# A key tile's sums directly behind its weighted values, one ring of PSUM banks before the attention, and a new placing of all steps

## The chip, the cores and the metric

The kernel runs on one core of one Trainium2 chip. The metric is the device time of one execution in microseconds (us), median of several runs. A profiled execution gives, beside its own time, a span (first to last instruction of the program) and the start and length of every instruction on each engine: PE (matrix multiplies; PEld is its loading of weights), DVE, ACT and POOL (elementwise work and reductions), SP (issues transfers). All of them run side by side and wait for each other through semaphores.

## The reference

Two layers over 4 sequences of 1024 positions and 128 features, in float32. Each layer is a mixing part and a part of experts, and each part ends in a residual sum and a layer norm.

```python
x = _layernorm(x + _L0_attn_ref(x, L0_attn_W0, ...))      # two recurrent (minGRU) layers
x = _layernorm(x + _L0_ffn_ref(x, L0_ffn_wg, ...))        # 8 experts, the best 2 of each position, silu
x = _layernorm(x + _L1_attn_ref(x, L1_attn_Wq, ...))      # attention with gates, below
x = _layernorm(x + _L1_ffn_ref(x, L1_ffn_gate_w, ...))    # 8 experts, the best 2 of each position, relu

# _L1_attn_ref: 8 query heads of 32 features, 2 key/value heads, 4 query heads to a key head
scores = jnp.einsum('bkgsd,bktd->bkgst', qg4, k) / jnp.sqrt(jnp.asarray(D, q.dtype))
attn = jax.nn.softmax(scores, axis=-1)
out = jnp.einsum('bkgst,bktd->bkgsd', attn, v)
out = out * jax.nn.silu(gate)
return out @ Wo
```

## The kernel before

**Attention.** For a sequence `b` the attention is cut into 4 groups (a key head and a half of the queries), and a group into 8 key tiles of 128 keys: 32 key tiles to a sequence, 128 in all. One key tile of four query heads takes these steps:

- `scores` (line 792), four on PE, one for each head `j`: 128 keys by 512 queries into one PSUM bank. ACT takes the exponential of each (line 1010) into `prob`. The scores own two banks, 5 and 6, so the score after next waits until ACT has read its bank.
- `values` (line 805): the weighted values, four matmuls each 32 columns of the array wide, side by side, into bank 2. The profile shows a step as x8, since each multiply has two passes.
- `sums` (line 816): the denominators, the same with a matrix of twos in place of the values, into bank 3. Both wait until all four exponentials of the tile are there.

```python
for j in range(G):
    mm = pe.matmul(ps[j * HD:(j + 1) * HD, OB], val[:, b % 2, t, g * HD:(g + 1) * HD],
                   prob[n % NP][:, j], start=t == 0, stop=t == NT - 1)
```

So that no exponential overflows, each query's largest score is subtracted. It is found ahead in `max` steps, 128 to a sequence: the scores once more with queries on partitions (PE, line 776), then a DVE reduction of the bank (line 1353). When the 32 of a group are done, `row` gathers them: DVE combines them (line 1360, `mneg`), PE turns them (line 782), DVE copies them and ACT's queue moves them to be one more row of the queries; the group's scores wait for that.

`take_out` divides a finished group by its denominators (ACT line 1019, DVE lines 1376 to 1383), and `project_out` (line 826) multiplies with the output weights.

**Side steps.** Everything else of the network is laid between the key tiles: recurrences (`gate`, `hidden`, `state`), norms (`norm_turn`, `norm_apply`, `norm_back`), routing (`logits`, `choose`, `ranks`), experts (`up` line 719, `down` line 730), the projections (`qkv`) and the turning of heads (`turn_heads`, whose copies on ACT are lines 991 to 1001). The side work of the next sequence runs beside the attention of this one, as does the second expert layer of the one before. Ahead of the first key tile there is a stretch of about 220 us without attention, in which the first sequence is made ready with experts in a dense form; behind the last there is a stretch of about 72 us.

**What sets the order.** `program()` gives every step a place, a number on a scale on which one key tile is 1 long, and sorts by it. Each engine then works its own instructions in that order. `KEY` holds the places within a tile: scores of tile k at k-0.43, k-0.11, k+0.13 and k+0.33, its values at k+1.06 and its sums at k+1.55. The key maxima stand at four to a tile, `KEY["ahead"]` tiles early. `AT`, `SECOND`, `FIRST` and `LAST` hold a start and a stop for each kind of side step. `LATER` and `LAGS` shift steps on single engines.

**PSUM banks.** Eight banks of 128x512 floats. `banks` entries in the same list set which banks side steps, maxima and scores take; a step takes the bank of its ring that was claimed longest ago and waits for that bank's reader. Before the attention the side steps have banks 2 to 7 and the maxima 0 and 1, and from place -18.7 the side steps 4 to 7 and the maxima 0 to 3. In the attention both share 0, 1, 4 and 7.

Of the kernel before, what the change touches and what calls it, by code (L numbers as in the profile page):

```python
# [187 lines left out]
def tile_range(c):  # L188
# [2 lines left out]

KEY = dict(score=(-0.43, -0.11, 0.13, 0.33), values=(0.06,), sums=(0.55,), max=(-0.02,),
           take=(0.46, 1.04, 0.67, 1.66, 2.02), row=(-1.39, -1.14), ahead=(2.25,))


def attention():

    out = []  # L200
    for kk in range(KT * BATCH):
        b, k = divmod(kk, KT)
        out += [(kk + KEY["score"][j], ("scores", b, k, j)) for j in range(G)]
        out += [(kk + 1 + KEY[name][0], (name, b, k)) for name in ("values", "sums")]
    ahead = NT + KEY["ahead"][0] - KEY["max"][0]
    out += [(n / G - ahead, ("max", *divmod(n, MAXIMA))) for n in range(MU, MAXIMA * BATCH)]
    for n in range(GCS * BATCH):
        b, gc = divmod(n, GCS)
        take = KEY["take"] if n + 1 < GCS * BATCH else [0.4 + 0.01 * part for part in range(TPC + 1)]
        out += [((n + 1) * NT + take[part], ("take_out", b, gc, part)) for part in range(TPC + 1)]  # L210
        out += [(n * NT + KEY["row"][x], (name, b, gc)) for x, name in enumerate(("row", "place")) if n]
    return out


def within(units, start, stop):

    out = []
    for n, unit in enumerate(units):
        for st in unit if isinstance(unit, list) else [unit]:
# [5 lines left out]

AT = dict(gru0=(-46.95, -43.2), gru1=(-42.9, -39.15), norm0=(-41.4, -38.65), norm1=(-38.75, -37.1),
          next=(-40.65, -39.65), route=(-37.25, -34.55), fetch=(-38.35, -35.05), scatter=(-34.1, -30.25),
          experts=(-29.9, -20), gather=(-19.25, -16.35), second0=(-17.3, -15.9), second1=(-15.9, -14.35),  # L230
          qkv=(-15.85, -9.95), heads=(-14.75, -5.6), ogate0=(0.85, 4.05), ogate1=(3.95, 7), third0=(30.25, 33.8),
          third1=(34.35, 36.75), route2=(36.25, 38.75), scatter2=(36.4, 45.25), fetch2=(43.15, 46.05),
          experts2=(44.85, 56.85), gather2=(58.75, 60.65), fourth0=(61.9, 66.75), fourth1=(65.85, 67.25))
SECOND = dict(gru0=(-34.9, -30.65), gru1=(-29, -24.75), norm0=(-25.75, -20.6), norm1=(-20.45, -16.55),
              next=(-5.65, -2.25), route=(-17.2, -16.95), fetch=(-3.8, -0.85), scatter=(-10.4, -8.15),
              experts=(-2.85, 10.5), gather=(13.6, 13.95), second0=(15.15, 16.5), second1=(16.15, 17.65),
              qkv=(16.2, 21.95), heads=(17.3, 24.4), ogate0=(34, 35.8), ogate1=(34.65, 37.8))
FIRST = dict(banks=(-18.7, -1.4), fetch0=(-73.9, -66.95), fetch1=(-49.9, -46.4), row=(-3.85, -1.85),
             gru0=(-72.1, -63.65), norm0=(-62.15, -57.35), route0=(-57.75, -53.2), dense0=(-54.75, -39.55),
             second0=(-39.5, -35.5), qkv0=(-36.8, -34.6), heads0=(-35.35, -30.2), max0=(-28.15, -15.8),  # L240
             gru1=(-47.85, -43.85), norm1=(-41.25, -39.35), route1=(-38.15, -36.55), dense1=(-38.9, -22.9),
             second1=(-22.05, -18.45), qkv1=(-18.6, -12.15), heads1=(-14.5, -10.2), max1=(-8.5, -3.7),
             next=(-43.85, -37.25), pack0=(-44.4, -15.85), pack1=(-0.25, 12.65))
LAST = dict(third0=(18.1, 23.45), route0=(25.95, 29.05), fetch0=(13.55, 18.65), dense0=(32.2, 35.1),
            fourth0=(37.6, 40.3), third1=(33.35, 34.75), route1=(34.5, 35.9), fetch1=(34.55, 34.6),
            dense1=(35.15, 36.5), fourth1=(39.25, 42.7))


def spaced(units, window, at=0, count=1, of=0):
# [25 lines left out]
def front(b):  # L275
    at = KT * b
    on = AT if b > 1 else SECOND
    shift = at if b > 1 else 0
    out = spaced(gate_steps(b, 0), AT["ogate0"], at) + spaced(gate_steps(b, 1), AT["ogate1"], at)
    if b == 0:  # L280
# [13 lines left out]
def back(b):  # L294
# [20 lines left out]
def program():  # L315
    out = attention()
    for b in range(BATCH):
        out += front(b) + (back(b) if b + 1 < BATCH else epilogue())
    out += [(-1000, ("banks", dict(side=(2, 3, 4, 5, 6, 7), max=(0, 1), score=(5, 6))))]
    out += [(FIRST["banks"][0], ("banks", dict(side=(4, 5, 6, 7), max=(0, 1, 2, 3), score=())))]  # L320
    out += [(-0.9, ("banks", dict(side=(0, 1, 4, 7), max=(0, 1, 4, 7), score=(5, 6))))]
    out += [(KT * BATCH + 0.5, ("banks", dict(side=(0, 1, 4, 5, 6, 7, 2, 3), max=())))]
    return sorted(out, key=lambda x: x[0])
# [1 line left out]


MAIN = ("scores", "values", "sums", "max", "row", "place", "take_out")
LATER = dict(act=0, vec=0, pool=0, sp=3.8)
LAGS = dict(vec=dict(up=0.07, evac=0), act=dict(up=0, evac=0))


def order_of(engine, placed):
# [1284 lines left out]
```

How the kernel before makes its waits and increments, by code:

```python
                def claim(*step):  # L583
                    if step in freed:
                        taken, count = freed[step]
                        pe.wait_ge(s[taken], count)
                    return bank[step]
# [1 line left out]
                def gate(b, k):  # L590
                    c, layer = divmod(k, 2)
                    if b == 0 and k == 0:
                        pe.wait_ge(gru_in, 16 * len(gru_parts))
                    if b == 0 and k == 1:
                        pe.wait_ge(gru_scaled, 2)
                    if k == 0 and b >= 1:
                        pe.wait_ge(s["x_in"], 16 * b)
                    if layer == 1:
                        pe.wait_ge(s["gru_state"], 2 * NC * b + k)
                    elif NC * b + c >= 1:
                        pe.wait_ge(s["norm0_in"], NC * b + c)
                    to = claim("gate", b, k)
                    x = x_seq[:, chunk(c)] if layer == 0 else hid[:]
                    pe.matmul(ps[:, to], gru_w[:, layer, 0:P], x, start=True, stop=True).then_inc(s["gate_mm"], 1)
# [7 lines left out]
                def norm_turn(b, c):  # L612
                    pe.wait_ge(s["norm0_in"], NC * b + c + 1)
                    if b == 0 and c == 0:
                        pe.wait_ge(const_made, 3)
                        pe.wait_ge(vec_const, 2)
                        pe.wait_ge(small_in, 16 * len(small))
                    to = claim("norm_turn", b, c)
                    for n, t in enumerate(tile_range(c)):
```

## Time and profile before

| | us |
|---|---|
| median of 3 runs (1175.7 to 1178.21) | 1177.99 |
| profiled execution, its time | 1179.13 |
| profiled execution, its span | 1177.1 |
| PE busy | 1058.8 (90%) |
| DVE busy | 798.5 (68%) |
| ACT busy | 653.5 (56%) |
| POOL busy | 269.2 (23%) |

Starts are counted from the span's start. PE's starts are measured, its ends are modelled: two multiplies in a row overlap in the rows, so the time that a step takes is best read from one start to the next. A row of the timeline that ends in `[0.54 <-ACT prob L1010]` says that the engine stood idle 0.54 us before it and that ACT's line 1010 ended the wait. PEclk is the granted clock as a share of 2.4 GHz.

### The profile page before, as it was taken

The numbers are of one execution on the slowest core, as the hardware profiler recorded it, in microseconds if no ns is written. First come the engines' busy times: TensorE is split into PE (matmuls) and PEld (weight loads), VectorE is DVE, ScalarE is ACT, GpSimd is POOL, SyncE is SP. The second block draws the span as 40 slices with busy tenths as digits, with TensorE's granted clock in tenths as the row PEclk, the third lists the DMA queues.
The fourth block names the chain that finished last, engine by engine and source line by source line (L and its number), as shares of the span: only waits on it lengthen the run. The fifth ranks groups of instructions, "written<-read, shape, count | busy, mean of one in ns | idle before, by whom it ended". The sixth has DMA issues, their size and how long they took to land.

```text
span 1177.1 us, 18208 instructions
## 1 busy us (share of the span) xinstructions
PE 1058.8 (90%) x6106; PEld 604.8 (51%) x6106; DVE 798.5 (68%) x2081; ACT 653.5 (56%) x1380; POOL 269.2 (23%) x266
## 2 busy tenths in 40 slices
PE   2989875899989899999999888999999989999997
PEld 1555553666334346665555346664564433565475
DVE  4477875757787777775867776775757777564463
ACT  1446634355478645444787545445887553666543
POOL 2342424000500032224100650315004105001310
PEclk7899975799989899999999989999999998999999
DMA  4114201654200031454432141554441002453120
GB/s 124 41 54 116 102 18 59 192 167 148 59 3 1 18 104 57 144 177 131 127 87 60 40 140 51 172 158 145 105 114 46 17 10 83 137 152 92 43 83 27
DMA packets 96211, 106.05 MB, mean 90 GB/s; under 512 B 12400, under 2 KB 74744, under 8 KB 96120
## 3 DMA queue, kind: packets, MB, share of 16 engines
q1 hardware_dynamic: 89464, 92.18, 26.9%
q0 software_dynamic: 6144, 12.60, 3.5%
q8 instruction: 49, 0.80, 0.3%
q14 instruction: 42, 0.34, 0.1%
q10 hardware_dynamic: 512, 0.13, 0.1%
HBM read 84.29 MB, written 26.22 MB: 94 GB/s over the span
## 4 chain that ended last, share of the span: by engine, by line
PE 57%; DVE 14%; issue 9%; POOL 9%; ACT 8%; DMA 3%; SPq 0%; ACTq 0%; DVEq 0%; POOLq 0%
PE ps L792 8%; PE ps L719 7%; PE ps L805 7%; PE ps L816 6%; PE ps L776 6%; PE ps L664 6%; POOL y L1463 5%; PE ps L730 4%; PE ps L674 4%; DVE mpart L1353 3%; POOL xs_rows L1445 3%; ACT qT L1001 2%; ACT xt L884 1%; PE ps L604 1%; ACT qT L1000 1%
## 5 line engine op out<-in xcount | busy, mean ns | idle before, releaser
L1353 DVE TENSOR_REDUCE mpart<-ps 128x1 f32<-128x512 f32 x512 | 340.3, 685 | 136.8 <-PE ps L776 135.5
L1010 ACT ACTIVATE prob<-ps 128x512 f32<-128x512 f32 x512 | 294.8, 597 | 216.1 <-PE ps L792 213.5
L792 PE MATMUL ps<-qT,kT 97*128 97x512 f32 x512 | 243.3, 479 | 3.7 <-ACT prob L1010 2.8
L776 PE MATMUL ps<-kT,qT 96*128 96x512 f32 x512 | 238.0, 469 | 8.8 <-DVE mpart L1353 5.7
L792 PEld LDWEIGHTS ps<-qT,kT 97*128 97x128 f32 x512 | 97.5, 192 | 211.7 <-ACT prob L1010 107.3
L1463 POOL DMA_INDIRECT y<-ys_rows,slot x96 | 91.9, 957 | 292.5 <-DMA ys_rows<-ys 158.4
L816 PE MATMUL ps<-prob,twos 128*32 128x512 f32 x1024 | 142.1, 628 | 0.0
L805 PE MATMUL ps<-prob,val 128*32 128x512 f32 x1024 | 140.3, 621 | 0.0
L1445 POOL DMA_INDIRECT xs_rows<-xt,slot x96 | 94.0, 980 | 181.6 <-DVE slot L1267 132.6
L776 PEld LDWEIGHTS ps<-kT,qT 96*128 96x128 f32 x512 | 102.1, 200 | 33.7 <-DVE mpart L1353 14.3
L719 PEld LDWEIGHTS ps<-xsT,w 128*128 128x128 f32 x828 | 110.2, 195 | 16.8 <-issue 9.1
L719 PE MATMUL ps<-xsT,w 128*128 128x128 f32 x828 | 113.6, 280 | 0.9 <-DMA w<-packed 0.4
L1426 POOL TENSOR_TENSOR rstd<-var_eps,minus_half 128x4 f32<-128x4 f32 x32 | 32.7, 1021 | 351.7 <-DVE var_eps L1107 351.5
L730 PEld LDWEIGHTS ps<-w,hT 128*128 128x128 f32 x552 | 71.8, 191 | 11.4 <-DVE hT L1284 3.4
L730 PE MATMUL ps<-w,hT 128*128 128x128 f32 x552 | 74.1, 276 | 2.8 <-DVE ys L1295 1.4
L1382 DVE RECIPROCAL rden<-rden 128x128 f32<-128x128 f32 x64 | 60.6, 947 | 8.6 <-ACT rden L1019 8.6
L664 PE MATMUL ps<-xT,w 128*128 128x512 f32 x128 | 63.3, 631 | 0.0
L1436 POOL TENSOR_TENSOR prob<-prob 128x512 f32<-128x512 f32 x32 | 44.2, 1384 | 76.3 <-DVE prob L1196 76.3
L936 ACT ACTIVATE hT<-ps 128x256 f32<-128x256 f32 x69 | 26.5, 384 | 49.7 <-PE ps L719 49.7
L1213 DVE SCALAR_TENSOR_TENSOR xt<-ps,r,xt 128x128 f32<-128x128 f32 x128 | 36.0, 343 | 24.6 <-PE ps L674 24.4
L1283 DVE SCALAR_TENSOR_TENSOR hT<-hT,ps 128x256 f32<-128x256 f32 x69 | 28.7, 416 | 27.9 <-ACT hT L936 27.9
L884 ACT ACTIVATE xt<-xt,var_eps,rstd 128x128 f32<-128x128 f32 x80 | 32.7, 482 | 22.9 <-DVE var_eps L1117 22.8
(186 smaller groups left out, 1338.9 us busy)
## 6 DMA issues: line engine op xcount, KB each, us to landing
w<-packed SPq DMA_DIRECT2D x69, 384.0 KB, 3.7
w<-packed SPq DMA_DIRECT2D x69, 321.0 KB, 3.3
xs<-xs_rows SPq DMA_DIRECT2D x30, 256.0 KB, 4.1
ys_rows<-ys SPq DMA_DIRECT2D x30, 256.0 KB, 4.5
x_seq<-in_xT SPq DMA_DIRECT2D x4, 512.0 KB, 3.9
w<-in_up SPq DMA_DIRECT2D x16, 128.0 KB, 2.3
w<-in_gate_up SPq DMA_DIRECT2D x16, 128.0 KB, 2.4
w<-in_down SPq DMA_DIRECT2D x16, 128.0 KB, 2.8
```

The lines of the kernel that those rows point to most:

```text
L664: mm = pe.matmul(ps[:, to], dense_w(i, n)[:, at:at + P], xT1[:, chunk(c)], start=True, stop=True)
L719: mm = pe.matmul(ps[:, bank["up", i, b, m], at + j * P:at + (j + 1) * P], w[:, n % NW, j * P:(j + 1) * P], x, start=True, stop=True)
L730: mm = pe.matmul(ps[:, to, cols], got[:, half * P:(half + 1) * P], w[:, n % NW, (4 - 2 * i + half) * P:(5 - 2 * i + half) * P], start=half ...
L776: pe.matmul(ps[:, to], qT[0:3 * HD, (b * GCS + m // MU) % NQS, j, t % TPC * P:(t % TPC + 1) * P], kT[0:3 * HD, b % 2, g, chunk(c)], start= ...
L792: pe.matmul(ps[:, to], kT[:, b % 2, group_and_chunk(gc)[0], t * P:(t + 1) * P], qT[:, (b * GCS + gc) % NQS, j], start=True, stop=True).the ...
L805: mm = pe.matmul(ps[j * HD:(j + 1) * HD, OB], val[:, b % 2, t, g * HD:(g + 1) * HD], prob[n % NP][:, j], start=t == 0, stop=t == NT - 1)
L816: mm = pe.matmul(ps[j * HD:(j + 1) * HD, DEN], twos[:], prob[n % NP][:, j], start=t == 0, stop=t == NT - 1)
L1010: act.activation(prob[n % NP][:, j], ps[:, bank["score", n * G + j]], ACT.Exp, scale=SCALE)\
L1353: vec.tensor_reduce(mpart[:, g, j, t, c:c + 1], ps[:, bank["max", b, m]], AX.X, ALU.max)\
L1382: then(vec.reciprocal(den, den))
L1445: pool.indirect_dma_start(xs_rows[i], bass.IndirectOffsetOnAxis(ap=slot[i][:, x, t:t + 1], axis=0), (xt0, xt2)[i][:, t], None).then_inc(s[ ...
L1463: pool.indirect_dma_start(y[:, x, t], None, ys_rows[i], bass.IndirectOffsetOnAxis(ap=slot[i][:, x, t:t + 1], axis=0)) .then_inc(s[f"gather ...
```

## The change

`sums` loses its own place: the four multiplies of a tile's sums now follow those of its values at once, at k+1.06. The two `banks` entries ahead of the attention become one, in which side steps and maxima share all eight banks. The key maxima come 0.69 tiles later with respect to the scores (about three of them). All windows of side steps have new numbers, most of them moved by 0.05 to 0.7 tiles. No instruction is added or dropped; line numbers behind `KEY` are one less.

```diff
-KEY = dict(score=(-0.43, -0.11, 0.13, 0.33), values=(0.06,), sums=(0.55,), max=(-0.02,),
-           take=(0.46, 1.04, 0.67, 1.66, 2.02), row=(-1.39, -1.14), ahead=(2.25,))
+KEY = dict(score=(-0.43, -0.11, 0.13, 0.33), values=(0.06,), max=(0.17,), take=(0.4, 0.98, 0.61, 1.85, 1.96),
+           row=(-1.39, -1.13), ahead=(1.75,))
...
-        out += [(kk + 1 + KEY[name][0], (name, b, k)) for name in ("values", "sums")]
+        out += [(kk + 1 + KEY["values"][0], (name, b, k)) for name in ("values", "sums")]
...
-AT = dict(gru0=(-46.95, -43.2), gru1=(-42.9, -39.15), norm0=(-41.4, -38.65), norm1=(-38.75, -37.1),
+AT = dict(gru0=(-46.45, -42.7), gru1=(-42.15, -39.4), norm0=(-41.4, -37.55), norm1=(-38.75, -37.1),
...
-    out += [(-1000, ("banks", dict(side=(2, 3, 4, 5, 6, 7), max=(0, 1), score=(5, 6))))]
-    out += [(FIRST["banks"][0], ("banks", dict(side=(4, 5, 6, 7), max=(0, 1, 2, 3), score=())))]
+    out += [(-1000, ("banks", dict(side=tuple(range(8)), max=tuple(range(8)), score=())))]
...
-LATER = dict(act=0, vec=0, pool=0, sp=3.8)
-LAGS = dict(vec=dict(up=0.07, evac=0), act=dict(up=0, evac=0))
+LATER = dict(act=0, vec=0, pool=0, sp=3.4)
+LAGS = dict(vec=dict(up=0, evac=0), act=dict(up=0, evac=0))
```

PE, key tiles 13 to 15 of the first sequence, where no side step stands between: line 792 is a score, 776 a key maximum, 805 the values, 816 the sums, 782 the turning of the maxima of group 2. Before:

```order
L805 MATMUL ps<-prob_158,val 32x512 x4
L792 MATMUL ps<-qT,kT 128x512
L776 MATMUL ps<-kT,qT 128x512
L792 MATMUL ps<-qT,kT 128x512
L776 MATMUL ps<-kT,qT 128x512
L816 MATMUL ps<-prob_158,twos 32x512 x4
L792 MATMUL ps<-qT,kT 128x512
L782 MATMUL ps<-ident,mneg 16x128
```

The same place now (each line number is one less):

```order
L804 MATMUL ps<-prob_158,val 32x512 x4
L815 MATMUL ps<-prob_158,twos 32x512 x4
L791 MATMUL ps<-qT,kT 128x512
L775 MATMUL ps<-kT,qT 128x512
L791 MATMUL ps<-qT,kT 128x512
L775 MATMUL ps<-kT,qT 128x512
L791 MATMUL ps<-qT,kT 128x512
L781 MATMUL ps<-ident,mneg 16x128
```

The sums went from behind the second maximum to behind the values, so that one score alone stands between the last maximum and the row's turning, and three short multiplies, and no longer a step of sums beside them, between a tile's third score and the next tile's first.

ACT, where key tile 24 begins: lines 1000 and 1001 copy turned heads out of PSUM, line 884 is the norm's scaling for sequence 2, line 1010 an exponential. Before:

```order
L1010 ACTIVATE prob_157<-ps 128x512
L884 ACTIVATE xt_77<-xt_77,var_eps_89,rstd_93 128x128 x4
L1010 ACTIVATE prob_157<-ps 128x512
L1000 ACTIVATE qT<-ps 64x2x256
L1001 ACTIVATE qT<-ps 32x2x256
L1000 ACTIVATE qT<-ps 64x2x256
L1001 ACTIVATE qT<-ps 32x2x256
```

And now:

```order
L1009 ACTIVATE prob_157<-ps 128x512 x2
L999 ACTIVATE qT<-ps 64x2x256
L1000 ACTIVATE qT<-ps 32x2x256
L999 ACTIVATE qT<-ps 64x2x256
L1000 ACTIVATE qT<-ps 32x2x256
L1009 ACTIVATE prob_157<-ps 128x512
L883 ACTIVATE xt_77<-xt_77,var_eps_89,rstd_93 128x128 x4
```

The four scalings of the norm now stand behind the copies of the heads, no longer ahead of them.

PE near the attention's end (key tiles 123 to 125), where neither maxima nor side steps stand between. Before:

```order
L792 MATMUL ps<-qT,kT 128x512 x2
L816 MATMUL ps<-prob_158,twos 32x512 x4
L792 MATMUL ps<-qT,kT 128x512 x2
L805 MATMUL ps<-prob_159,val 32x512 x4
L792 MATMUL ps<-qT,kT 128x512 x2
L816 MATMUL ps<-prob_159,twos 32x512 x4
```

And now:

```order
L804 MATMUL ps<-prob_158,val 32x512 x4
L815 MATMUL ps<-prob_158,twos 32x512 x4
L791 MATMUL ps<-qT,kT 128x512 x4
L804 MATMUL ps<-prob_159,val 32x512 x4
L815 MATMUL ps<-prob_159,twos 32x512 x4
L791 MATMUL ps<-qT,kT 128x512 x4
```

Scores came in twos with values or sums between; now four stand in a row, with two banks to write to.

## Rows read from the trace of the kernel before

**Rows 1.** Waits of PE and ACT: engine line, releaser, us in total, times, longest
```profile
PE ps L782 <- DVE mneg L1360: 14.4, 7, 4.4
PE ps L628 <- ACT xt L884: 13.8, 6, 5.5
...
PE ps L776 <- DVE mpart L1353: 5.7, 7, 1.5
...
ACT prob L1010 <- PE ps L792: 213.5, 207, 5.1
```

**Rows 2.** Windows: us, busy us of each engine, granted clock, DMA share, GB/s
```profile
core 0: us, PE busy (x) PEld busy (x) DVE busy (x) ACT busy (x) POOL busy (x), PEclk, DMA share, GB/s
30.00:60.00 30.00, 28.50 (x103) 16.62 (x104) 15.54 (x45) 12.11 (x23) 10.56 (x9) 0.88 0.12 40
983.00:1008.00 25.00, 25.00 (x148) 10.49 (x148) 19.87 (x33) 13.54 (x26) 9.19 (x10) 1.00 0.32 98
384.00:400.00 16.00, 13.88 (x79) 6.05 (x77) 13.37 (x24) 12.63 (x25) 1.01 (x1) 0.89 0.00 1
```

**Rows 3.** Timeline of PE, one bare key tile: start us, us, line, count
```profile
984.10 1.07 PE L805 MATMUL ps<-prob,val 128*32 128x512 f32 x8
985.09 0.50 PE L792 MATMUL ps<-qT,kT 97*128 97x512 f32 x1
985.43 0.40 PE L776 MATMUL ps<-kT,qT 96*128 96x512 f32 x1
985.66 0.40 PE L792 MATMUL ps<-qT,kT 97*128 97x512 f32 x1
985.90 0.39 PE L776 MATMUL ps<-kT,qT 96*128 96x512 f32 x1
986.22 1.07 PE L816 MATMUL ps<-prob,twos 128*32 128x512 f32 x8
...
988.34 0.64 PE L805 MATMUL ps<-prob,val 128*32 128x512 f32 x4
```

**Rows 4.** Timeline of PE, the one place where sums and values touch
```profile
1103.32 1.07 PE L816 MATMUL ps<-prob,twos 128*32 128x512 f32 x8
1104.33 1.06 PE L805 MATMUL ps<-prob,val 128*32 128x512 f32 x8
```

**Rows 5.** The page's group of exponentials: busy us, mean ns of one
```profile
L1010 ACT ACTIVATE prob<-ps 128x512 f32<-128x512 f32 x512 | 294.8, 597 | 216.1 <-PE ps L792 213.5
```

**Rows 6.** Timeline of ACT: the exponentials of the same bare tile
```profile
985.63 1.09 ACT L1010 ACTIVATE prob<-ps 128x512 f32<-128x512 f32 x2 [1.03 <-PE ps L792]
```

**Rows 7.** Timeline of ACT and PE where a score waited for an exponential
```profile
374.65 1.08 ACT L1010 ACTIVATE prob<-ps 128x512 f32<-128x512 f32 x2
...
375.30 0.50 PE L792 MATMUL ps<-qT,kT 97*128 97x512 f32 x1 [0.54 <-ACT prob L1010]
375.64 0.40 PE L776 MATMUL ps<-kT,qT 96*128 96x512 f32 x1
```

**Rows 8.** Timeline of PE near the attention's end, where no maxima are left
```profile
1080.03 1.06 PE L805 MATMUL ps<-prob,val 128*32 128x512 f32 x8
...
1083.35 1.07 PE L805 MATMUL ps<-prob,val 128*32 128x512 f32 x8
```

**Rows 9.** Timeline of PE and DVE: maxima turned into a row, first sequence, group 2
```profile
314.86 0.39 PE L776 MATMUL ps<-kT,qT 96*128 96x512 f32 x1
...
316.03 0.17 DVE L1360 TENSOR_REDUCE mneg<-mpart 128x16 f32<-128x32 f32 x1
...
316.51 0.28 PE L782 MATMUL ps<-ident,mneg 128*16 128x128 f32 x1
```

**Rows 10.** Timeline of PE and ACT: two maxima that waited for a bank
```profile
160.84 0.80 PE L776 MATMUL ps<-kT,qT 96*128 96x512 f32 x1 [1.41 <-DVE mpart L1353]
...
387.38 1.64 ACT L884 ACTIVATE xt<-xt,var_eps,rstd 128x128 f32<-128x128 f32 x4
...
391.83 0.69 PE L776 MATMUL ps<-kT,qT 96*128 96x512 f32 x1 [1.78 <-ACT qT L1001]
```

More of the change, by code:

```diff
@@ L224 @@
 KT = GCS * NT
-AT = dict(gru0=(-46.95, -43.2), gru1=(-42.9, -39.15), norm0=(-41.4, -38.65), norm1=(-38.75, -37.1),
[L229 to L243, printed above, removed]
@@ L244 @@
-LAST = dict(third0=(18.1, 23.45), route0=(25.95, 29.05), fetch0=(13.55, 18.65), dense0=(32.2, 35.1),
-            fourth0=(37.6, 40.3), third1=(33.35, 34.75), route1=(34.5, 35.9), fetch1=(34.55, 34.6),
-            dense1=(35.15, 36.5), fourth1=(39.25, 42.7))
+AT = dict(gru0=(-46.45, -42.7), gru1=(-42.15, -39.4), norm0=(-41.4, -37.55), norm1=(-38.75, -37.1),
+          next=(-42.25, -39), route=(-37.25, -34.55), fetch=(-38.35, -35.45), scatter=(-33.85, -30.35),
+          experts=(-29.9, -20), gather=(-19.15, -16.35), second0=(-17.3, -15.8), second1=(-15.9, -14.35),
+          qkv=(-15.85, -9.85), heads=(-14.75, -5.6), ogate0=(0.85, 4.05), ogate1=(4.05, 7), third0=(30.15, 33.8),
+          third1=(34.35, 36.75), route2=(36.25, 38.75), scatter2=(38.4, 45.25), fetch2=(43.15, 46.05),
+          experts2=(44.85, 56.85), gather2=(58.75, 60.75), fourth0=(62.15, 67), fourth1=(65.85, 67.25))
@@ new lines @@
+SECOND = dict(gru0=(-34.9, -30.65), gru1=(-29, -24.75), norm0=(-25.6, -20.7), norm1=(-20.45, -16.55),
+              next=(-9.75, -3.9), route=(-17.1, -16.85), fetch=(-3.8, -0.65), scatter=(-10.4, -6.65),
+              experts=(-2.95, 10.4), gather=(12.35, 12.45), second0=(15.15, 16.5), second1=(16.15, 17.45),
+              qkv=(16.2, 21.95), heads=(17.3, 24.4), ogate0=(35.85, 41.15), ogate1=(34.55, 39.35))
+FIRST = dict(banks=(-18.2, 1.35), fetch0=(-77.1, -68.45), fetch1=(-49.9, -45.65), row=(-3.1, -1.95),
+             gru0=(-70.35, -60.65), norm0=(-61.9, -57.2), route0=(-57.5, -53.2), dense0=(-54.75, -39.55),
+             second0=(-39.5, -35.25), qkv0=(-36.8, -35.5), heads0=(-35.35, -30.2), max0=(-28.15, -15.8),
+             gru1=(-47.85, -43.85), norm1=(-41.25, -39.35), route1=(-38.05, -36.8), dense1=(-38.9, -22.9),
+             second1=(-22.05, -18.7), qkv1=(-18.1, -11.65), heads1=(-13.85, -10.05), max1=(-8.75, -6.05),
+             next=(-46.5, -37.8), pack0=(-46.4, -18.35), pack1=(-0.25, 12.65))
@@ L249, in spaced @@
+LAST = dict(third0=(18.1, 23.45), route0=(27.55, 29.9), fetch0=(16.15, 24.3), dense0=(31.85, 35.25),
+            fourth0=(37, 37.4), third1=(33.25, 34.8), route1=(34.7, 36.1), fetch1=(34.55, 34.55),
+            dense1=(35.45, 36.8), fourth1=(39.3, 45))
 def spaced(units, window, at=0, count=1, of=0):
```

## The prediction, made before the changed kernel ran

> **What bounds the kernel now.** I read the page's busy times first. PE is busy 1058.8 us of a span of 1177.1, every other engine far less. The waits come second [rows 1]: PE's own are few and short. The longest sum, 14.4 us in 7 pieces, is for the row of maxima (`mneg`), then 13.8 us for norms. It waited 5.7 us for a bank that DVE had yet to read. ACT in turn waited 213.5 us for scores: it has time, PE has none. The windows come third [rows 2]: from 983 to 1008 us PE is busy throughout, at the full 2.4 GHz, and the reader sees that ACT is so for half of it. So the order of work counts in two ways: by what PE pays between two unlike steps, and by the waits that a new order makes. Last I read single key tiles, start by start.
>
> **The saving: one change of shape less in each tile.** In a bare tile, one without side steps, a score that follows a maximum and a maximum that follows a score start 0.24 us apart (985.66 to 985.90). Ahead of the sums it is 0.32 (985.90 to 986.22). The first score behind the values needs 0.34 until its successor starts (985.09 to 985.43). The values themselves take 0.99 (984.10 to 985.09) [rows 3]. So a block of four narrow matmuls costs 0.08 at its head and 0.10 behind it, beyond its own time. Where sums and values touch, 1.01 us lie between their starts, 0.02 more than the block's own 0.99 [rows 4]. Joined, the two blocks of a tile save 0.08 + 0.10 - 0.02 = 0.16 us by these rounded rows. Over all tiles at full clock the medians of the same differences come to 0.18, and I take 0.17. That holds for 127 tiles, all but the one where they touch already: 21.6 us of PE's own time.
>
> **What it costs: the third score to the next tile's first.** These two use the same bank, so ACT must have read the third score before the first one of the next tile. The sums stood between them. In a bare tile the third score starts at 985.09, and its exponential at 985.63, 0.54 later; one takes 0.60, a pair 1.09 [rows 3, 5, 6]. It is ready 1.14 us behind the score's start. Where a score truly waited, it started 0.05 behind the end of the exponential (374.65 + 0.60 to 375.30), and its successor came 0.34 later in place of 0.24, since its weights were not loaded ahead [rows 7]. Now only two maxima and a score stand between: 0.34 + 3 x 0.24 = 1.06 us. The next score can start at 1.19: 0.13 of waiting and 0.10 for late weights, with rounding 0.25 us. I counted such places in the new order, with two maxima and no side step between: 34. That is 8.5 us, against 34 x 0.17 = 5.8 saved there, so bare tiles get a little longer, from 4.24 us (984.10 to 988.34) to about 4.3.
>
> Where no maxima are left, a tile takes 3.32 us, values to values [rows 8]. Four scores now stand in a row. The pair of exponentials is done 0.54 + 1.09 = 1.63 behind the third score, so the next tile's second score starts at 1.68; 0.40 to the values and 2.00 for both blocks make 4.08. That is 0.76 more net, or 0.93 ahead of the saving; there are 5 such tiles: 4.7 us.
>
> In some 17 other tiles the score had under 1.2 us to spare behind its exponential, since that stood in ACT's queue behind side work. Such an exponential may come later by the 1.0 us by which the third and fourth score now come later, or not at all if the side work sets its time. Bounds: below nothing is excluded, as no score gains a later reader; so 0 and 17 x 0.9 = 15 us. I take 4, near the lower end, since ACT's side copies there are released by other steps and do not move with the scores.
>
> **The rows of maxima.** PE's turning of the row (line 782) waits for DVE: maximum at 314.86, `mneg` at 316.03, turning at 316.51, 1.17 and 0.48 behind [rows 9]. Before, sums and a score filled that time; now a score alone does. Unwaited, PE would be there 0.5 us behind the maximum, and DVE is done at 1.17 + 0.17, so a wait of about 0.8 arises where there was none; behind the turning, the rest of PE's queue stands. There are 16 rows. The first lies ahead of the attention. Three had 1.1 us or more to spare. For the other 12 the bounds are nothing (DVE's backlog sets the time, as in the 4.4 us wait [rows 1], in which nothing of PE's order matters) and 1.1 us each, 13 us in all. I take half a microsecond each: 6 us.
>
> **What the new placing takes away.** At 390 us a maximum waited 1.78 us for a bank that ACT was to clear of turned heads. Ahead of these copies in ACT's queue stood 1.64 us of norm scaling [rows 10], which is now placed behind them. The wait should go, and with it a drop of the clock to 1.2 GHz, which shows as a mean of 0.89 over 16 us [rows 2]: 16 x 0.11 = 1.8 us lost. Together 3.5 us, where the low bound is 0, if the norm is then late. The norms' turnings (longest wait 5.5 [rows 1]) are placed with up to 0.8 us more PE work ahead in three places: 2 us. The 5.5 us one itself follows a chain of gathers that begins when the last expert is done, so it moves with PE and stays. The ring of eight takes away the 1.41 us wait for a bank at 160 us [rows 10], which lies ahead of the logits on which the route hangs: 1 us. Before the attention PE waits mostly for norms, route and scatter, in an order that is the same but for a few neighbours; nothing there. That the maxima come three places later gives 3 x 0.24 us at the start and takes it back at the end.
>
> **The sum.** -21.6 + 8.5 + 4.7 + 4 + 6 - 3.5 - 2 - 1 = -4.9 us. The profiled execution took 1179.1; it would take 1174.2. It was 1.1 above the median of the runs, 1178.0, so I predict 1173.
>
> **Rivals.**
> The waits are covered (1159 to 1168). ACT waits 213.5 us for scores [rows 1] and the order leaves side work between most tiles. If the 4 and the 6 are nothing and the bare tiles pay half, 14 us go: 1159. Against it, the bare tile has no cover by its own starts [rows 3, 6]. Chance 0.14.
> It is eaten exactly (1175.6 to 1180.4). A measurement tells 0.2% of the time, 2.4 us, from no change. PE's saving ahead of the gathers' norm at 321 us and ahead of other chains would be waited away at the next of them. For it: 5.5 us of waiting there. Against it: the chain begins behind PE's own work. Chance 0.15.
> Two score banks and two blocks in a row make it slower (over 1180.4). One mechanism: with sums behind the values, the last two scores of a tile come a microsecond later and all that reads them or follows them with a fixed delay has that much less cover, exponentials and rows alike. At its upper ends it costs 8.5 + 4.7 + 15 + 13 = 41 us against 28 saved: 1191. It decides from the point at which these waits together pass 28 us; the middle of their bounds, 27, is close to it. Chance 0.28.
> Short idle makes PE's clock oscillate (far above). The new waits are 0.1 to 0.3 us, in 34 places. From 30 to 60 us, with 1.5 us idle in pieces, the clock was 0.88; where PE never idled it was 1.00 [rows 2]. If each bare tile ran at 1.2 GHz, 34 x 4.24 = 144 us would take twice as long: some 1320. The Trainium skill ("TensorE: Matmul & The Clock Gate", section "A second HAM failure mode: psum-queue depth-cycling") says that short idles between groups of matmuls that cycle through PSUM banks can make the clock go back and forth. By that rule this would happen; this trace shows no drop in a stretch with idles as short as these. Chance 0.03.
>
> **How the numbers follow.** My forecast, 1168 to 1175.6 with 1173 as its value, has 0.40. Faster is it and the first rival: 0.54. The same is 0.15. Slower is 0.28 + 0.03 = 0.31. The range leaves out about a tenth on either side: 1159, where the first rival ends, to 1189, just below the third's upper end. The forecast's own range is 1168 to 1176.
>
> **What would show it.** Right: sums start 1.01 us behind values throughout; bare tiles of about 4.3 us with line 791 waiting for ACT by 0.1 to 0.2; tiles near the end of about 4.1 us in place of 3.32; waits for `mneg` of about 20 us in place of 14.4; no wait at key tile 24 for a bank of turned heads. Wrong: if PE's busy time does not fall by some 20 us, the saving is not there; if waits for exponentials and `mneg` grow by more than 28 us, it is slower; if bare tiles stay at 4.1, the first rival holds.

## The result

The changed kernel is slower by 1.3%: 1193.48 us against 1177.78 (medians of 10 runs each), ratio 1.013 with a 95% interval of 1.0107 to 1.0153. One of the changed kernel's ten runs took 1265.23 us at a granted clock of 0.81; the ratio leaves it out. The prediction was 1173, with 0.31 on slower; the time lies above its range.

The page of the changed kernel: span, busy times, PE's busy share and granted clock in 40 slices.

```profile
span 1190.3 us, 18208 instructions
PE 1046.3 (88%) x6106; PEld 621.4 (52%) x6106; DVE 798.3 (67%) x2081; ACT 648.8 (55%) x1380; POOL 269.3 (23%) x266
...
PE   2989965899788889898998989898899898999997
...
PEclk8898975899999899899999889999999998999999
```

PE is busy 12.5 us less than before (1058.8), and yet the span is 13.2 us longer. So what counts is where PE stands still and at what clock it works. The attention and what follows it, the kernel before first and the changed one second (the columns are those of [rows 2]):

```profile
222.00:1177.10 955.10, 894.32 (x5466) 502.19 (x5466) 654.59 (x1663) 559.68 (x1192) 196.45 (x202) 0.97 0.32 93
```

```profile
222.00:1190.30 968.30, 884.59 (x5469) 518.69 (x5467) 655.61 (x1667) 554.82 (x1192) 196.34 (x202) 0.95 0.32 91
```

In these two executions the attention begins at the same time (first score at 221.57 and 221.53), so all of their difference lies here. PE idles 83.7 us in it (968.30 - 884.59), before 60.8. From the starts of PE's instructions and the granted clock of each stretch I made an account for this and every later kernel: PE's work as if all at 2.4 GHz, its idle time, and what it lost by working at 1.2 GHz. For the attention and after, in us:

| kernel | work | idle | lost by clock |
|---|---|---|---|
| before | 871.7 | 52.0 | 22.3 |
| changed | 847.1 | 74.9 | 37.2 |
| difference | -24.6 | +22.9 | +14.9 |

Idle here is the sum of the idle times that the trace gives ahead of PE's instructions. The windows show some 9 us more in both kernels, nearly all of it behind PE's last instruction (1168.4 of 1177.1, 1181.5 of 1190.3). A wait so short that the rows overlap across it counts as work, so the table gives the saving too low. The saving is there, the waits ate most of it, and the clock came on top.

Where the loss arises shows when the start of a tile's first score is counted from the attention's first score, here as the difference to the kernel before (e1, in the next section, has the joining alone):

| first score of key tile | 16 | 24 | 64 | 104 | end |
|---|---|---|---|---|---|
| changed kernel, us | -2.2 | +0.7 | +7.5 | +12.1 | +13.2 |
| e1, us | -2.2 | +2.0 | +13.9 | +18.7 | +19.8 |

In tiles 0 to 15 PE of the kernel before stands idle 0.1 us in all, and there the change gains. All of the loss comes behind them, mostly where chains of other engines stop PE. The waits of PE that answer to [rows 1]:

```profile
PE ps L781 <- DVE mneg L1359: 23.7, 14, 3.9
PE ps L627 <- ACT xt L883: 18.0, 8, 5.8
...
PE ps L791 <- ACT prob L1009: 9.3, 11, 1.7
```

The row's wait was 14.4 in 7 pieces and is 23.7 in 14; that for the norms was 13.8 and is 18.0. For the last line the kernel before had:

```profile
PE ps L792 <- ACT prob L1010: 2.8, 5, 1.0
```

Of the 22.9 us of idle that the attention gained, 8.8 are for rows of maxima, 6.5 for exponentials, 3.7 for banks with turned heads and 2.9 for norms; the rest is spread.

Two predicted places. A bare tile now (answering [rows 3]):

```profile
1000.33 1.06 PE L804 MATMUL ps<-prob,val 128*32 128x512 f32 x8
1001.21 1.04 PE L815 MATMUL ps<-prob,twos 128*32 128x512 f32 x8
1002.18 0.50 PE L791 MATMUL ps<-qT,kT 97*128 97x512 f32 x1
1002.52 0.40 PE L775 MATMUL ps<-kT,qT 96*128 96x512 f32 x1
1002.75 0.40 PE L791 MATMUL ps<-qT,kT 97*128 97x512 f32 x1
1002.98 0.39 PE L775 MATMUL ps<-kT,qT 96*128 96x512 f32 x1
1003.37 0.50 PE L791 MATMUL ps<-qT,kT 97*128 97x512 f32 x1
...
1004.51 1.06 PE L804 MATMUL ps<-prob,val 128*32 128x512 f32 x8
```

4.18 us, where I expected 4.3 and it took 4.24. The wait for the exponential hides in the rows: from the maximum at 1002.98 to the score 1003.37 are 0.39 instead of 0.24, and the score takes 0.33 to its successor instead of 0.24. That is the 0.25 us of my working. What it had wrong is the pair of blocks: values to sums 0.88, sums to the next step 0.97, 1.85 in all, where I had put 0.99 + 1.01 = 2.00. A tile without maxima (answering [rows 8], which took 3.32):

```profile
1095.08 1.07 PE L804 MATMUL ps<-prob,val 128*32 128x512 f32 x8
1095.96 1.04 PE L815 MATMUL ps<-prob,twos 128*32 128x512 f32 x8
1096.93 0.73 PE L791 MATMUL ps<-qT,kT 97*128 97x512 f32 x2
1098.12 0.99 PE L791 MATMUL ps<-qT,kT 97*128 97x512 f32 x2 [0.45 <-ACT prob L1009]
1099.04 1.06 PE L804 MATMUL ps<-prob,val 128*32 128x512 f32 x8
```

3.96 us, about the 4.08 of my working, and again the pair of blocks is the difference. At key tile 24 the wait for a bank of turned heads is gone [rows 10], but two others stand in its place, since the exponentials now stand behind the copies in ACT's queue:

```profile
392.74 0.50 PE L791 MATMUL ps<-qT,kT 97*128 97x512 f32 x1 [1.73 <-ACT prob L1009]
...
394.75 0.80 PE L791 MATMUL ps<-qT,kT 97*128 97x512 f32 x1 [1.24 <-ACT prob L1009]
```

**Where the row's wait comes from.** Before key tile 40 the DVE combines the maxima of a group. The kernel before:

```profile
487.97 0.34 PE L698 MATMUL ps<-upto,ones 128*128 128x8 f32 x2
...
489.47 1.06 PE L816 MATMUL ps<-prob,twos 128*32 128x512 f32 x8
...
492.62 0.18 DVE L1360 TENSOR_REDUCE mneg<-mpart 128x16 f32<-128x32 f32 x1
492.86 0.28 PE L782 MATMUL ps<-ident,mneg 128*16 128x128 f32 x1 [1.89 <-DVE mneg L1360]
492.89 0.48 PE L776 MATMUL ps<-kT,qT 96*128 96x512 f32 x1
```

The changed kernel:

```profile
491.92 0.34 PE L697 MATMUL ps<-upto,ones 128*128 128x8 f32 x2
...
496.57 0.18 DVE L1359 TENSOR_REDUCE mneg<-mpart 128x16 f32<-128x32 f32 x1
496.80 0.38 PE L781 MATMUL ps<-ident,mneg 128*16 128x128 f32 x1 [3.08 <-DVE mneg L1359]
496.84 0.78 PE L775 MATMUL ps<-kT,qT 96*128 96x512 f32 x1
```

In both, 4.65 us lie between PE's last step of the ranks and DVE's `mneg` (487.97 to 492.62, 491.92 to 496.57). In between DVE works off its queue, small routing steps above all, and from 488.35 on the trace shows no idle time of DVE (none over 0.15 us). Before, PE did the sums in that time, for nothing. Now the sums stand elsewhere and PE waits 1.19 us longer. And the maximum behind the wait takes 0.78 instead of 0.48: the clock fell.

### The profile page after: what moved, and what is told of

Same layout as the page of the kernel before. It is cut to its first block, busy times and chain, and to the rows that moved or that the text cites. A ratio compares the mean times of both kernels' runs of the same rounds, so it can differ in the third digit from the quotient of the medians.

```text
span 1190.3 us, 18208 instructions
## 1 busy us (share of the span) xinstructions
PE 1046.3 (88%) x6106; PEld 621.4 (52%) x6106; DVE 798.3 (67%) x2081; ACT 648.8 (55%) x1380; POOL 269.3 (23%) x266
## 4 chain that ended last, share of the span: by engine, by line
PE 64%; DVE 14%; issue 7%; ACT 7%; POOL 6%; DMA 2%; SPq 0%; ACTq 0%; DVEq 0%; POOLq 0%
PE ps L804 9%; PE ps L791 9%; PE ps L815 7%; PE ps L718 7%; PE ps L775 6%; PE ps L663 6%; PE ps L729 5%; PE ps L673 4%; POOL y L1462 4%; DVE mpart L1352 3%; ACT xt L883 2%; PE ps L738 1%; ACT qT L1000 1%; PE ps L603 1%; POOL xs_rows L1444 1%
## 5 line engine op out<-in xcount | busy, mean ns | idle before, releaser
L791 PE MATMUL ps<-qT,kT 97*128 97x512 f32 x512 | 247.6, 486 | 9.8 <-ACT prob L1009 9.3
L775 PE MATMUL ps<-kT,qT 96*128 96x512 f32 x512 | 226.1, 448 | 8.8 <-ACT qT L1000 6.7
L804 PE MATMUL ps<-prob,val 128*32 128x512 f32 x1024 | 148.1, 653 | 0.0
L718 PEld LDWEIGHTS ps<-xsT,w 128*128 128x128 f32 x828 | 111.7, 198 | 21.0 <-issue 13.9
L815 PEld LDWEIGHTS ps<-prob,twos 128*32 128x32 f32 x1024 | 35.1, 117 | 86.3 <-issue 75.1
```

The source lines that it names most:

```text
L718: mm = pe.matmul(ps[:, bank["up", i, b, m], at + j * P:at + (j + 1) * P], w[:, n % NW, j * P:(j + 1) * P], x, start=True, stop=True)
L775: pe.matmul(ps[:, to], qT[0:3 * HD, (b * GCS + m // MU) % NQS, j, t % TPC * P:(t % TPC + 1) * P], kT[0:3 * HD, b % 2, g, chunk(c)], start= ...
L791: pe.matmul(ps[:, to], kT[:, b % 2, group_and_chunk(gc)[0], t * P:(t + 1) * P], qT[:, (b * GCS + gc) % NQS, j], start=True, stop=True).the ...
L815: mm = pe.matmul(ps[j * HD:(j + 1) * HD, DEN], twos[:], prob[n % NP][:, j], start=t == 0, stop=t == NT - 1)
```

## The experiments

All ratios are to the kernel before, run on the same chip. "Apart" means the sums at their old place, "joined" directly behind the values.

**Joining alone, and the placing alone.** `e1_joined_only` is the kernel before with

```diff
-        out += [(kk + 1 + KEY[name][0], (name, b, k)) for name in ("values", "sums")]
+        out += [(kk + 1 + KEY["values"][0], (name, b, k)) for name in ("values", "sums")]
```

> The kernel before with one edit: a tile's sums placed directly behind its values. In the changed kernel PE's work counted at full clock is 24.6 us less in the attention, PE's idle time 22.9 us more, and half-clock stretches cost 14.9 us more. Theory A (the joining itself costs its saving, by waits for exponentials and for the rows of maxima and by the clock drops behind them): work falls by about 24, the two waits grow by 15, the clock costs some 8 more; the time is 1178 within 4 us. Theory B (the new windows and places do the harm, the joining is good): the waits grow by no more than 8 and the clock by 3; 1160 to 1167.

Measured: 1199.05, ratio 1.0159 (1.0111 to 1.0207). Work 850.7, idle 83.3, clock 31.9. Theory A's terms came (work -21.0, the two waits +18, clock +9.6), but idle as a whole grew by 31.3, and the time missed the ranges of both theories.

`e2_after_apart` is the changed kernel with `sums=(0.55,)` and the old line.

> The changed kernel with one edit: the sums stand at their old place, half a tile behind the values. Theory A: PE works 24 us more, waits 15 less, and the clock gives 8 back: about the 1193 of the changed kernel, within 5 us. Theory B: the windows and places cost some 30 us whatever stands where, and the saving goes on top: 1205 to 1215.

Measured: 1197.81, ratio 1.0146 (1.0099 to 1.0193). Work 872.5, idle 68.2, clock 22.2. The time is in theory A's range; PE works 25.4 us more than in the changed kernel, waits only 6.7 less, and the clock gives 15.0 back.

So both halves of the change cost about 1.5% alone, and together they cost 1.3%, not 3. Joined in the old places the time rises by 18 us; in the new places joining saves 25.4 us of work and pays for it with 6.7 of idle and 15.0 of clock. That leaves 3.7 us between two profiled executions, and the ratios, 1.013 and 1.0146, have overlapping intervals. The new places alone give PE 16 us more idle, where my sum had a gain of 6.5 us. Which of the many new places does it was not tried, but for the maxima's, below. The largest new wait there is a projection that waits for a bank behind DVE's maxima (5.7 us in all, 2.76 and 2.92 at key tiles 49 and 81). The new places do not help ahead of the attention either: its first score came at 217.6 to 221.8 us in six profiled kernels with the old places, at 220.5 to 224.0 in ten with the new (the four kernels with short reductions below are left aside).

**The maxima's places.** `e4_before_key_max` has only `max`, `take`, `row` and `ahead` of the changed `KEY`, `e8_after_old_max` is the changed kernel with those of the kernel before.

> The kernel before with only the new places of maxima, row and take_out (maxima 0.69 tiles later, take_out shifted by up to 0.2), the sums at their old place. Theory A: nothing of the saving or the cover changes, since sums still stand between a maximum and the row: 1176 to 1182. Theory B: maxima that come later leave DVE less time, waits for rows grow by 9 us and bring clock drops: 1188 or more.

> The changed kernel with the maxima, row and take_out at the places of the kernel before, so that a maximum is made 0.69 tiles earlier again; the sums stay behind the values. On the kernel before, the new places alone cost 5.8 us. If that cost is the same here: 1187. If the new places are what lets the joined order work (they were made for it): 1197 to 1203.

Measured: 1186.81, ratio 1.0078 (1.0046 to 1.0109), and 1192.83, ratio 1.0113 (1.0061 to 1.0165); both times lie between the two expectations. Later maxima cost 0.8% in the old order (idle +9.0). In the joined order old and new places cannot be told apart.

**The row's wait taken away.** `e3_after_ready_row`: PE turns a constant in place of `mneg`.

```diff
-                    pe.wait_ge(s["max_neg"], done("row", b, gc))
...
-                    pe.transpose(ps[0:G * TPC, to, 0:P], mneg[:, gc], ident[:]).then_inc(s["mrow_turned"], 1)
+                    pe.transpose(ps[0:G * TPC, to, 0:P], ones[:, 0:G * TPC], ident[:]).then_inc(s["mrow_turned"], 1)
```

> The changed kernel, but PE's turning of a row of maxima reads a constant matrix in place of the maxima, so it waits for nothing; what is subtracted from the scores is then a constant, and the rest of the work is as it was. If the waits for the rows (23.7 us) are lost time and each brings a drop of the clock behind it (about 10 us of the 37 lost at half clock): 1193 - 24 - 10 = 1159, within 6. If such a wait is only moved to the next one (DVE's backlog is still there, and PE meets it at the next bank): 1180 to 1190.

Measured: 1183.39, ratio 1.0013 (0.9985 to 1.0041). 21.3 us of waits in the attention went, but idle fell only by 7.3 (74.9 to 67.6): waits for norms grew by 4, for banks that DVE reads by 6. The time is in the range of the second expectation (1180 to 1190): most of a removed wait comes back at the next one. The kernel before, whose rows wait 12.5 us in the attention, was not run this way, so how much of the 1.2% is owed to the change stays open.

`e6_after_early_mneg` gives DVE's combining a place of its own, 0.43 tiles ahead of the turning.

> The changed kernel, but DVE's combining of a group's maxima stands 0.43 key tiles ahead of PE's turning of them, directly behind the last maximum of that group in DVE's queue; nothing else moves. With no wait at all for the rows the time was 1183.4. If the wait is DVE's short backlog of one or two later maxima, the lead takes most of the 23.7 us away and the time is 1182 to 1186. If DVE lies further behind than that (the turning waits for the last maximum of the group itself), half of it or more stays: 1188 to 1193.

Measured: 1186.92, ratio 1.005 (1.0029 to 1.0071). The row's waits fall from 21.3 to 9.9, idle as a whole does not (75.8), the clock's loss does (31.4). The time is just above the first range.

**Three banks for the scores.** `e5_after_three_banks`:

```diff
-    out += [(-0.9, ("banks", dict(side=(0, 1, 4, 7), max=(0, 1, 4, 7), score=(5, 6))))]
+    out += [(-0.9, ("banks", dict(side=(0, 1, 4), max=(0, 1, 4), score=(5, 6, 7))))]
```

> The changed kernel with three PSUM banks for the scores (5, 6, 7) during the attention and three (0, 1, 4) for maxima and side steps. Theory C (the exponentials' latency over two score banks is what the joined order pays for): the 9.6 us that PE waits for exponentials go, bare key tiles fall from 4.2 to 4.1 us and those without maxima from 4.0 to 3.3; maxima wait little more: 1180 to 1186. Theory D (DVE's backlog of maxima decides): one bank less to hold maxima costs far more than the scores gain, waits for a bank that DVE reads grow by 15 us or more: over 1200.

Measured: 1231.75, ratio 1.0433 (1.0381 to 1.0485). Nearly all waits for exponentials go, and idle rises to 105.5, as theory D had it:

```profile
PE ps L775 <- DVE mpart L1352: 12.8, 17, 1.7
PE ps L775 <- ACT qT L1000: 11.8, 10, 1.9
```

A maximum that waits for a bank holds all of PE's queue; three banks are too few for maxima and side steps.

**Work for PE while it waits.** `e7_after_busy_wait` has eight extra multiplies ahead of six rows, `e9_after_narrow_busy` the same, 16 columns wide.

```diff
+                    to = claim("row", b, gc)
+                    for _ in range(8 if b and gc < 2 else 0):
+                        pe.matmul(ps[:, to], kT[0:3 * HD, b % 2, 0, 0:P],
+                                  kT[0:3 * HD, b % 2, 0, 0:CH], start=True, stop=True)
                     pe.wait_ge(s["max_neg"], done("row", b, gc))
-                    to = claim("row", b, gc)
```

> The changed kernel, with eight extra multiplies of 512 columns (1.9 us) on PE directly ahead of its wait for a row of maxima, at the six rows where it waited 2.6 to 3.9 us in the changed kernel (the first two groups of sequences 1 to 3); their result is thrown away. Clock theory (a stop of PE brings 3.4 us or more at 1.2 GHz behind it, a cost that my sum lacked): five or six of the 18 drops in the attention go, half-clock time falls by 20 to 34 us, the time by 8 to 15: 1178 to 1185. Rival (the time lost behind a wait is set by DVE, at half clock or full): the clock rises but the waits behind it grow as much: 1191 to 1196.

> The changed kernel with the eight extra multiplies at the same six rows as in the kernel that became 1.1% faster by them, but 16 columns wide instead of 512, so that PE still stands still for most of each wait. Clock theory (the wide ones helped because PE was working when the wait ended): the drops behind these rows stay, half-clock time in the attention stays at about 74 us, the time at 1190 to 1194. Rival (the extra instructions helped by shifting PE against DVE): 1182 to 1187.

Measured: 1184.03, ratio 1.0024 (1.0000 to 1.0048), and 1191.69, ratio 1.0093 (1.0061 to 1.0125). Both are in the range of the clock theory. Forty-eight useless multiplies made the kernel about 1% faster; with narrow ones the interval overlaps that of the changed kernel. The row before key tile 40 with wide ones, in the timeline, and the window around and behind it:

```profile
493.51 1.99 PE L781 MATMUL ps<-kT 96*128 96x512 f32 x8
...
496.53 0.18 DVE L1362 TENSOR_REDUCE mneg<-mpart 128x16 f32<-128x32 f32 x1
...
496.76 0.28 PE L784 MATMUL ps<-ident,mneg 128*16 128x128 f32 x1 [1.26 <-DVE mneg L1362]
496.80 0.48 PE L775 MATMUL ps<-kT,qT 96*128 96x512 f32 x1
497.12 1.06 PE L718 MATMUL ps<-xsT,w 128*128 128x128 f32 x8
```

```profile
494.00:500.80 6.80, 5.54 (x39) 3.23 (x37) 4.94 (x14) 1.82 (x4) 4.87 (x5) 1.00 0.68 212
```

And with narrow ones; the window begins in the wait for the row:

```profile
495.52 0.95 PE L781 MATMUL ps<-kT 96*128 96x16 f32 x8
...
498.76 0.38 PE L784 MATMUL ps<-ident,mneg 128*16 128x128 f32 x1 [2.29 <-DVE mneg L1362]
498.80 0.77 PE L775 MATMUL ps<-kT,qT 96*128 96x512 f32 x1
499.37 1.91 PE L718 MATMUL ps<-xsT,w 128*128 128x128 f32 x8
```

```profile
497.60:504.40 6.80, 5.64 (x24) 3.83 (x28) 3.48 (x9) 1.58 (x3) 4.97 (x7) 0.50 0.51 167
```

The wait ends at the same point of DVE's chain in both, 4.66 and 4.65 us behind the ranks. With wide multiplies the clock stays at 2.4 GHz and the step behind takes 1.06; with narrow ones it is 1.2 GHz for 6.8 us and the same step takes 1.91. The clock, not a shift of PE against DVE, is what the multiplies buy.

**The same at the longest waits, in both kernels.** `e10_before_all_busy` has such multiplies at nine places of the kernel before, `e11_after_all_busy` at fifteen of the changed one; `e12_early_mneg_busy` adds the early combining.

```diff
+BUSY = {('row', 1, 1): 6, ('row', 2, 0): 14, ('row', 2, 1): 6, ('row', 3, 0): 9, ('project_out', 1, 1): 12, ('project_out', 2, 1): 12, ('norm_back', 1, 1, 0): 20, ('norm_back', 0, 2, 1): 6, ('norm_back', 0, 3, 1): 9}
```

> The kernel before, its order kept, with extra multiplies of 512 columns (6 to 20 of them, 0.24 us each) ahead of its nine longest waits of PE in the attention (4 rows of maxima, 2 output projections, 3 norms); their results are thrown away. Clock theory: of the 44.7 us at half clock some 15 stay, so 12 to 15 us come back: ratio to the kernel before 0.987 to 0.992. Rival (the kernel before loses nothing by its clock, since its stops end on chains that do not run on PE): 0.998 or more.

> The changed kernel with such multiplies (5 to 21) ahead of its 15 longest waits in the attention for rows, projections, norms and ranks. Clock theory: of 74.4 us at half clock some 25 stay and 20 to 25 us come back: ratio to the kernel before 0.993 to 0.998; against the kernel before with the same help the change would then cost 0 to 8 us instead of 15. If the clock is only a small part of the loss: 1.003 or more.

> The same, with DVE's combining of the maxima 0.43 key tiles ahead of PE's turning and 3 multiplies at each of the six rows. The early combining alone took 0.8% from the changed kernel. If both add: 0.988 to 0.993. If the waits for rows are covered twice: as the kernel without the early combining.

Measured: 0.9889 (0.9848 to 0.9929), 1.0034 (1.0004 to 1.0065) and 1.001 (0.9986 to 1.0034). The clock of the whole span is 0.959 and 0.953, from 0.941 and 0.929. The first is in the range of the clock theory, and the kernel before becomes faster than both kernels of the comparison. The second is just above the point that was to say that the clock is a small part. The third, within the noise of the second, fits waits that are covered twice. But the second half of the clock theory falls: with the clock nearly repaired in both, they are still 16 us apart (1167.4 and 1183.7; 12.6 of it in the attention of the profiled executions). In the changed kernel the clock gave back 24.7 us, and 13.6 of them went into longer waits (idle and extra multiplies together 88.5, from 74.9); in the kernel before it was 4.9 of 15.5. The faster PE becomes in the changed kernel, the more it waits.

**Quick readers.** Four kernels in which each reduction of a maximum, and in two of them each exponential, covers only the first 256 columns; the rest is left out.

> The kernel before, with every reduction of a maximum and (from the fourth key tile on) every exponential over the first 256 columns only; the rest is left out. Sequence of PE unchanged. Both theories: PE is bound by its own work, its waits for rows and banks shrink: ratio to the kernel before 0.975 to 0.99. It is the base for the next kernel.

> The same shortened reductions and exponentials, with the sums directly behind the values (the one edit that made the kernel before 1.6% slower). Theory E (the joined order loses because four scores and four maxima then follow each other with nothing between, and their readers on ACT and DVE, 0.6 and 0.69 us each, cannot keep up): with quick readers the 21 us of PE work saved show, and it is 12 to 20 us faster than the kernel above. Rival F (it loses by chains that do not run through these two readers: norms, copies of heads, recurrences, and the clock behind them): it stays 8 to 18 us slower than the one above.

> The kernel before with only the reductions over 256 columns; base for the next one. 0.98 to 0.995 of the kernel before.

> The joined order with only the reductions over 256 columns. Theory E with DVE as the reader that matters: 8 us or more faster than the one above. Theory E with ACT's exponentials as the reader that matters: within 6 us of it, and the gain comes only with the short exponentials. Rival F: 8 to 18 us slower.

| | apart | joined | joined against apart |
|---|---|---|---|
| as it is | 1.000 | 1.0159 | +18 us |
| short reductions | 0.9865 | 0.9995 | +16 us |
| short reductions and exponentials | 0.9765 | 0.9775 | +3 us |

The intervals of the single ratios are 0.003 to 0.006 wide on either side. DVE's speed on the maxima is not what the joined order lacks. With short exponentials some 13 of the 18 us go, within several us either way. That is more than the waits for score banks: it takes work off ACT as a whole, whose busy time in the attention falls from 560 to 465 us. With them short, joining saves 31.7 us of PE's work instead of 21.0 (868.9 to 837.2), which fits the short hidden waits of the bare tiles. But idle still rises by 30.2 (38.8 to 69.0). In the apart kernel (e13) and in the joined one (e14):

```profile
PE ps L628 <- ACT xt L884: 14.2, 7, 5.3
PE ps L782 <- DVE mneg L1360: 11.0, 7, 2.5
```

```profile
PE ps L628 <- ACT xt L884: 18.5, 7, 7.6
PE ps L782 <- DVE mneg L1360: 18.0, 8, 4.1
```

In the attention waits grew by 7.1 us for rows, 6.4 for turned heads, 5.2 for exponentials, 4.0 for norms and 3.4 for recurrences.

With both readers short theory E had expected 12 to 20 us of gain, F a loss of 8 to 18; it is a loss of 3. With the reductions alone F holds.

**Leaving the sums where they were free.** `e17_joined_but_rows` joins all tiles but the one whose sums stood ahead of a row's turning; `e18_busy_part_joined` is e10 with the sums joined only in tiles 0 to 7 and 112 to 119.

```diff
-        out += [(kk + 1 + KEY[name][0], (name, b, k)) for name in ("values", "sums")]
+        out += [(kk + 1 + KEY["values"][0], ("values", b, k))]
+        out += [(kk + 1 + KEY["values" if kk % NT != 5 else "sums"][0], ("sums", b, k))]
```

> The kernel before with the sums joined to the values in all key tiles but one in eight: the tile whose sums used to stand directly ahead of PE's turning of a row of maxima keeps them there. Joined in all tiles it was 1.6% slower, waits for rows rose from 12.5 to 23.4 us. Theory G (a sums step that stood ahead of a wait set by another engine was free there; moved, it costs its 1 us in full, and the clock drops more): the waits for rows go back to 12 to 14 us, and the time by 10 to 16: ratio 1.002 to 1.008, though only an eighth of the saving in work is given up. Rival (the time lost is spread over all tiles, rows are no more than where it shows): 1.013 to 1.017.

> The kernel before with the extra multiplies ahead of its nine longest waits (which alone gave 0.989), and the sums joined only in key tiles 0 to 7 and 112 to 119. In these two stretches PE never waited more than 0.3 us in either order, and the joined order was 1.9 and 2.3 us shorter there. Theory G: the saving holds where no wait follows: 4 us, ratio 0.984 to 0.987. If the saved time is waited away at the chain behind tile 15: 0.988 to 0.991.

Measured: e17 1.0097 (1.0061 to 1.0132). Waits for rows in the attention are 13.4 us, as before the joining (12.5), from 23.4: here theory G is met. The time fell by 0.6%, 7 us, short of the 10 to 16 expected, and the intervals of the two ratios overlap. In the profiled executions the attention and what follows is only 1.1 us shorter than in e1: idle fell by 6, PE's work rose by 5, the waits for banks that DVE reads by 3. The other 4 us between the two executions lie ahead of the attention, where nothing was changed. So the edit shows that the sums cover the rows' waits; that this gives back time, it does not show. e18: 1165.23, ratio 0.9826 (0.9788 to 0.9865), the fastest of the kernels that leave nothing out, and 1.7% faster than the kernel before. Against e10 its attention and what follows are 3.5 us shorter (941.0 from 944.5), close to the 4 expected, but the intervals of the two ratios overlap, and the 3.5 are made up of work -3.7, idle +3.6 and clock -3.4, one stretch at 1.2 GHz less. What belongs to the joining is in the first tiles: 2.2 us ahead at tile 16, and still 2.1 at tile 24, with PE's waits between. Its first eight tiles take 55.1 us, PE busy throughout; in e10 they take 56.9:

```profile
222.20:277.30 55.10, 55.08 (x375) 36.92 (x376) 35.54 (x69) 28.80 (x61) 0.00 (x0) 1.00 0.65 194
```

## Why the prediction was wrong

The step that failed is the price of the waits that a new order makes. The sum as predicted and as the account has it:

| us | predicted | account |
|---|---|---|
| PE's work | -21.6 | -24.6 |
| waits | +18.5 | +22.9 |
| clock | -1.8 | +14.9 |
| sum | -4.9 | +13.2 |

The 18.5 are the sum's waits with the 1.8 of clock taken out: 8.5 + 4.7 + 4 + 6 - 1.7 - 2 - 1. Of the 18.1 us between the two sums, 16.7 are the clock, for which the sum had nothing but a gain. By its own steps:

- **The saving** (21.6 us): right in mechanism, too low for a tile. The joined pair takes 1.85 us (1000.33 to 1002.18), not 2.00. The 1.01 of [rows 4] was not the price of two blocks that touch. There the values waited for an exponential:

```profile
1103.19 1.08 ACT L1010 ACTIVATE prob<-ps 128x512 f32<-128x512 f32 x2 [0.57 <-PE ps L792]
...
1104.33 0.16 PEld L805 LDWEIGHTS ps<-prob,val 128*32 128x32 f32 x8 [0.85 <-ACT prob L1010]
```

The exponential ends at 1104.27 and the values start 0.06 behind it. PE's work fell by 24.6 in the changed kernel, 21.0 in e1 and 31.7 between e13 and e14. PE's busy time fell by only 12.5, which by the prediction's own sign would have said that the saving is not there; but a step at 1.2 GHz counts there with its doubled length.

- **The exponentials** (8.5 + 4.7 + 4 = 17.2): right in mechanism, and in size in the two tiles shown: with 2.00 put right to 1.85, the working gives 4.17 for the bare tile (measured 4.18) and 3.93 for the end tile (3.96). That the whole term is 17 is not shown: e13 to e16 shorten all exponentials and free ACT for everything else too.
- **The rows of maxima** (6): in size near, 8.8 in the attention. The wrong step is the lower bound: "DVE's backlog sets the time ... in which nothing of PE's order matters", so nothing was to be paid there. It is true of when the wait ends, and wrong for what it costs. Where another engine's chain sets the end of a wait, whatever PE does ahead of it is free; a sums step taken from there lengthens the wait by its full microsecond (1.89 to 3.08), and is paid for at its new place. In what time that comes to, e17 leaves open.
- **The new placing** (-3.5 - 2 - 1 = -6.5): wrong in sign. e2 has the placing without the joining and is 1.5% slower, with 16.2 us more idle and the clock as before. The wait at key tile 24 went and two of 1.73 and 1.24 took its place; norms wait 4.2 us longer in the changed kernel, not 2 less; nothing was gained ahead of the attention. I had credited waits that go without looking for what became last in their place.
- **The clock** (-1.8 within the step above, otherwise nothing): +14.9 us. The trace of before already had a stretch at 1.2 GHz at or behind every one of the seven stops of 1.9 us or more, and behind the 1.78 us one at key tile 24 [rows 2, 10]; my sum priced new waits at their length alone. Yet the clock by itself does not carry the difference: where it was nearly repaired in both kernels (e10, e11), waits stood in its place.
- **The rivals.** The side that came true was the third, beyond its upper end (1191), and not by its mechanism alone: it had neither the placing nor the clock. The clock that swings in bare tiles did not come: from 995 to 1008 us it is 1.00. The sign that I gave for the third did not fire: waits for `mneg` and for exponentials grew by 9.3 and 6.5 us, far less than 28.

How the 13 us split among these causes is only roughly settled. The parts do not add (1.6% and 1.5% make 1.3%), and the idle that stays with quick readers, 30 us against 31.7 of work saved, is spread over rows, turned heads, exponentials, norms and recurrences and was not taken apart further.

## What to carry over

PE's busy time is not a budget from which a saving can be drawn. Here the saving showed in the first 16 tiles, where PE hardly waits, and was gone behind the next waits that other engines' chains end. So look up for each moved step whether it stood ahead of such a wait. Price a stop of PE with the clock behind it, and where a stop cannot be removed, give PE wide multiplies to do until it ends; here that alone gave 1.1% in either kernel (e7, e10). Try the parts of a change apart and together: these two cost 1.6% and 1.5% alone and 1.3% together.

## What was new about the hardware

- In the attention PE's clock fell to 1.2 GHz for stretches of 3.4, 6.8 or 10.2 us: 18 of them in the changed kernel, 11 in the kernel before, 10 with the sums apart (e2), 3 with extra work at the waits (e10). Of PE's stops of 1.4 us or more, 17 of 20 had such a stretch at them or within 5 us behind them in the changed kernel, 9 of 12 in the kernel before, 9 of 16 in e2, so the length of a stop alone does not decide it; what else does is not shown. With eight multiplies of 512 columns in the wait at key tile 40 the clock stayed at 1.00, with eight of 16 columns it did not (0.50).
- A 512-column multiply behind a group of expert multiplies (128 columns each) takes 0.315 us to its successor at full clock, against 0.235 behind another of 512 (medians of 17 cases and more): a first step of a new kind pays 0.08. A score that waited for its exponential pays 0.10 (0.34 in [rows 7]). The Trainium skill ("TensorEngine Tiling (Array Packing)", section "Key Properties") says that changing the tiling mode drains TensorE. The rows fit that, since going into and out of the 32-column form costs 0.08 and 0.10 us [rows 3], and they show a cost of the same kind where no such form is involved.
- Two groups of four 32-column multiplies behind each other cost less than two alone: at full clock 0.88 us from the start of the values to that of the sums and 0.97 from there to the next step (the changed kernel, medians of over 100 tiles), against 0.996 for each in the kernel before.
